# Row lists by products of zeros and ones, and rows gathered and scattered block by block, in a mixture-of-experts layer

### What does this kernel compute?

```python
x = x + mla(layernorm(x))
x = x + ffn(layernorm(x))

def ffn(x):                      # cut to what matters here
    x = x + grouped_attention(rms(x, ln_w)) @ wo
    h = rms(x, ff_ln_w)          # 2048 tokens x 256
    topv, topi = top_k(h @ wg, 4)
    weights = zeros(2048, 16).at[token, topi].set(softmax(topv))
    a = silu(h @ w1[e]) * (h @ w3[e])        # for every expert e, 256 x 256
    return x + sum_e (a @ w2[e]) * weights[:, e]
```

### What was edited?

The table holds only the expert of each step, and TensorE alone reads it, one register load a step into a named register that the later product with w2 uses again. `sorted_rows` and its zero fills are gone: SyncE stores `h` in the order of the tokens (`h_rows`, row 0 of zeros). For each of 79 steps VectorE and TensorE work out which (token, choice) stands in each of the 128 places: `rows_of` marks a pair's place within its block, times the pair's number, `blocks_of` marks its block, and the product of the two sums to the pair's number. From that come `token_row` and `out_row`. During the blocks GpSimd gathers each block's rows from `h_rows` and scatters its results to `expert_rows`, which stands in the order of tokens and choices. The combine reads it in order, in six parts, into the room of `w13[1]`. The last six experts of w2 load during the routing, since their room holds scratch tiles until then.

```diff
-BLOCKS = B * S * TOPK // P + E
+BLOCKS = (B * S * TOPK + E * (P - 1)) // P
...
 def route(...):
+        rows_of = w13[0][:, 8:16].rearrange("p e k h -> p (e k h)").rearrange("p (n r) -> p n r", r=P)
+        blocks_of = [sb(f"blocks_of{r}", [P, PART, EVEN], F32R) for r in range(2)]
...
         @block.sync
+            def store(g):
+                sp.wait_ge(h_done, U * (g + 1))
+                sp.dma_start(h_rows[1:].rearrange("(t p) d -> p t d", p=P)[:, U * g:U * g + U, :], h[:, U * g:U * g + U, :]).then_inc(h_stored, 16)
...
+            sp.wait_ge(blocks_done, 2 * GROUPS)
...
+            sp.dma_start(*w2_last).then_inc(w2_loaded, 16)
+            sp.wait_ge(h_stored, 16 * GROUPS)
+            sp.wait_ge(w2_loaded, 16)
         @block.gpsimd
...
-            for g in range(GROUPS):
-                wait_alone(pool, slot_done, g + 1, passed)
-                for n in range(U * TOPK * g, U * TOPK * (g + 1)):
-                    nc.gpsimd.indirect_dma_start(out=sorted_rows, out_offset=bass.IndirectOffsetOnAxis(ap=slot[:, n:n + 1], axis=0),
-                                                 in_=h[:, n // TOPK, :], in_offset=None).then_inc(scattered, 16)
-            pool.wait_ge(scattered, 16 * TILES * TOPK)
...
         @block.tensor
+            for c in range(2 * GROUPS):
+                pe.wait_ge(rows_done, c // 2 + 1)
+                pe.wait_ge(blocks_done, c + 1)
+                for n in range(PART):
+                    last = nc.tensor.matmul(ps_found[c // GROUPS], rows_of[:, PART * c + n, :], blocks_of[c % 2][:, n, :],
+                                            start=(c % GROUPS == 0 and n == 0), stop=(c % GROUPS == GROUPS - 1 and n == PART - 1))
+                last.then_inc(blocks_read, 1)
...
         @block.scalar
-            for g in range(GROUPS):
-                exps(g)
-                if g + 1 < GROUPS:
-                    copies(g + 1)
-                split_hi(g)
+            for g in range(1, GROUPS):
+                copies(g)
+            split_hi(0)
+            split_hi(1)
+            act.wait_ge(shifted_done, 1)
+            nc.scalar.activation(shifted[:], shifted[:], ACT.Exp).then_inc(exped, 1)
+            act.wait_ge(blocks_read, 2 * GROUPS)
+            split_hi(2)
+            split_hi(3)
...
         @block.vector
             def place_rows(g):
...
-                then(nc.vector.scalar_tensor_tensor(out=slot_f[:], ...
-                nc.vector.tensor_copy(slot[:, U * TOPK * g:U * TOPK * (g + 1)], slot_f[:]).then_inc(slot_done, 1)
+                then(nc.vector.tensor_copy(rank_int[:], rank[:, mine]))
+                then(nc.vector.tensor_scalar(rank_int[:], rank_int[:], P - 1, None, ALU.bitwise_and))
+                then(nc.vector.tensor_copy(in_block[:, mine], rank_int[:]))
+                nc.vector.tensor_tensor(edge[:, mine], rank[:, mine], in_block[:, mine], ALU.subtract)
+                for n in range(CHOICES * g, CHOICES * (g + 1)):
+                    last = nc.vector.tensor_scalar(rows_of[:, n, :], row_number[:], in_block[:, n:n + 1], out_number[:, n:n + 1],
+                                                   ALU.is_equal, ALU.mult)
+                last.then_inc(rows_done, 1)
...
+            def place_blocks(g):
+                mine = slice(CHOICES * g, CHOICES * (g + 1))
+                then(nc.vector.tensor_tensor(picked, hot[:, mine, :], across(skipped[:], CHOICES), ALU.mult))
+                then(nc.vector.tensor_reduce(chosen[:], picked, AX_X, ALU.add))
+                then(nc.vector.scalar_tensor_tensor(out=edge[:, mine], in0=chosen[:], scalar=float(P), in1=edge[:, mine], op0=ALU.mult, op1=ALU.add))
+                for half in range(2):
+                    c = 2 * g + half
+                    part = slice(PART * c, PART * (c + 1))
+                    if c >= 2:
+                        dve.wait_ge(blocks_read, c - 1)
+                    nc.vector.tensor_tensor(blocks_of[half][:], along(edge[:, part], EVEN), across(starts[:], PART), ALU.is_equal)\
+                        .then_inc(blocks_done, 1)
...
-            def gather_rows(g):
...
+            choose(0)
+            choose(1)
+            place_rows(0)
+            choose(2)
+            place_rows(1)
+            choose(3)
...
+            place_rows(2)
+            lengths()
+            place_rows(3)
             for g in range(GROUPS):
-                gather_rows(g)
-            split_lo(GROUPS - 1)
+                place_blocks(g)
+            experts_of_blocks()
+            split_lo(0)
+            row_lists()
+            split_lo(1)
+            gate()
+            split_lo(2)
+            split_lo(3)

 def experts_sorted(...):
+        parts = [(0, 4), (4, 8), (8, 12), (12, 14), (14, 15), (15, 16)]
...
         @block.sync
+            for g in range(B):
+                if g:
+                    sp.wait_ge(x1_added, g)
+                sp.dma_start(x1[:], x1_groups[g]).then_inc(x1_loaded, 16)
+            for c in range(BODY_E):
+                sp.wait_ge(y_stored[c], 16 * len(range(c, BLOCKS, BODY_E)))
+            sp.wait_ge(up, BLOCKS)
+            results = expert_rows[1:CAP * TOPK + 1].rearrange("(t p k) d -> p t (k d)", p=P, k=TOPK)
+            for n, (t0, t1) in enumerate(parts):
+                sp.dma_start(taken[:, t0:t1], results[:, t0:t1]).then_inc(taken_done[n], 16)
...
         @block.gpsimd
-            for n in range(TILES * TOPK):
...
-                nc.gpsimd.indirect_dma_start(out=taken[n % GATHERS][:], out_offset=None, in_=expert_rows,
...
+            def gather(s):
+                if s >= BODY_E:
+                    wait_alone(pool, x_turned, s - BODY_E + 1, passed)
+                nc.gpsimd.indirect_dma_start(out=rows[s % BODY_E][:], out_offset=None, in_=h_rows,
+                                             in_offset=bass.IndirectOffsetOnAxis(ap=token_row[:, s:s + 1], axis=0))\
+                    .then_inc(rows_loaded[s % BODY_E], 16)
+
+            def scatter(s):
+                wait_alone(pool, y_done, s + 1, passed)
+                nc.gpsimd.indirect_dma_start(out=expert_rows, out_offset=bass.IndirectOffsetOnAxis(ap=out_row[:, s:s + 1], axis=0),
+                                             in_=y[s % BODY_E][:], in_offset=None).then_inc(y_stored[s % BODY_E], 16)
+
+            for s in range(AHEAD):
+                gather(s)
+            for s in range(BLOCKS):
+                if s + AHEAD < BLOCKS:
+                    gather(s + AHEAD)
+                if s < B:
+                    pool.wait_ge(x1_loaded, 16 * (s + 1))
+                    xr = x_res[:, NT * s:NT * s + NT, :].rearrange("p t d -> p (t d)")
+                    nc.gpsimd.tensor_tensor(xr, xr, x1[:], ALU.add).then_inc(x1_added, 1)
+                if s >= 2:
+                    scatter(s - 2)
+            scatter(BLOCKS - 2)
+            scatter(BLOCKS - 1)
         @block.tensor
+            named = [pe.alloc_register(f"ex_expert{c}") for c in range(BODY_E)]
+            def load_expert(i, c):
+                entries = table[0:1, 0:BODY_E * TRIPS].rearrange("o (i c) -> o i c", c=BODY_E)
+                pe.reg_load(named[c], entries[0:1, i, c:c + 1])
...
-                    mine = named(pe, 0, 0, 0, c, E) if first else named(pe, 0, 4, j, c, E)
-                    if not first or c >= 2:
-                        older = named(pe, 0, 0, 0, c - 2, E) if first else named(pe, 0, 2, j, c, E)
+                    load_expert(i, c)
...
 def build(...):
-        fills = [(sorted_rows[CAP * e:CAP * e + CAP].rearrange("(p r) d -> p r d", p=P), zeros) for e in range(E)]
+        fills = [(h_rows[0:1], mask[0:1, 0:D])]
```

More of the change, by code:

```diff
@@ L1259, in route @@
[L1259 to L1264, removed]
@@ L1265, in route @@
-        cells = picked
-        gather_f = sb("gather_f", [P, U * TOPK])
+        ff_w, h = sb("ff_w", [P, D]), sb("h", [P, TILES, D])
+        room = w2[:, 10:16].rearrange("p e k d -> p (e k d)")
+        hot, h_now, before, picked, behind, edge, logits = (
+            room[:, a:a + n] for a, n in ((0, 1024), (1024, 1024), (2048, 272), (2320, 256), (2576, 256), (2832, 64), (2896, 64)))
+        hot, picked, behind, before = (t.rearrange("p (n e) -> p n e", e=E) for t in (hot, picked, behind, before))
@@ L1267, in route @@
+        counts, n_blocks, skipped, upto_e, below = (sb(n, [P, E]) for n in ("counts", "n_blocks", "skipped", "upto_e", "below"))
+        done_e, expert = sb("done_e", [P, 1]), sb("expert", [P, 1])
+        number, token_int = sb("number", [P, BLOCKS]), sb("token_int", [P, BLOCKS], I32)
+        rows_of = w13[0][:, 8:16].rearrange("p e k h -> p (e k h)").rearrange("p (n r) -> p n r", r=P)
+        blocks_of = [sb(f"blocks_of{r}", [P, PART, EVEN], F32R) for r in range(2)]
         ps_t = [psum(f"ps_t{u}") for u in range(U)]
@@ L1287, in _ @@
                                  hbm[name].rearrange("(n e) (k p) h -> n p (e k) h", e=4, p=P)[g]).then_inc(w_loaded[g], 16)
+            def store(g):
+                sp.wait_ge(h_done, U * (g + 1))
```

(195 more changed lines are left out.)

173 lines of the change are left out of this document (72 added, 101 removed).

### What does the profiler show before the change?

One profiled execution on the slowest core, in us unless ns is written; L12 is line 12 of the kernel. 1 busy time (PEld: TensorE's weight loads), 2 busy tenths in 40 slices (PEclk: granted clock), 3 DMA queues, 4 the chain that ended last, 5 costly groups with the idle time before them and its releaser, 6 DMA issues. The chain is left out here.

```text
span 2506.8 us, 50009 instructions
## 1 busy us (share of the span) xinstructions
PE 2096.3 (84%) x13222; PEld 1635.0 (65%) x13223; DVE 1485.5 (59%) x4487; ACT 1259.8 (50%) x3705; POOL 1026.4 (41%) x1578
## 2 busy tenths in 40 slices
PE   7769999999999999856799999999999951699950
PEld 5447877777787787645577777777777650466630
DVE  2456666666666666467666666767667654233333
ACT  2336666666666666434466565656565651233310
POOL 0134444444444444355455555555555447200026
PEclk9979999999999999978899999999999975799985
DMA  7169300000000000055300100100100052322224
GB/s 199 49 190 344 121 13 10 0 0 21 2 0 13 10 0 0 32 186 197 108 17 15 33 15 17 31 17 15 33 13 19 32 169 98 101 80 80 81 77 129
DMA packets 126812, 160.79 MB, mean 64 GB/s; under 512 B 14896, under 2 KB 108848, under 8 KB 125744
## 3 DMA queue, kind: packets, MB, share of 16 engines
q1 hardware_dynamic: 120624, 143.50, 18.2%
q0 software_dynamic: 6144, 16.79, 2.1%
HBM read 81.08 MB, written 79.17 MB: 64 GB/s over the span
## 5 line engine op out<-in xcount | busy, mean ns | idle before, releaser
L614 POOL TENSOR_SCALAR la_probs<-la_probs,la_inverse 128x512 f32<-128x512 f32 (+3 forms) x512 | 263.5, 535 | 371.5 <-DVE la_inverse L910 371.5
L614 POOL TENSOR_SCALAR ga_probs<-ga_probs,ga_inverse 128x512 f32<-128x512 f32 (+3 forms) x512 | 263.5, 535 | 250.5 <-DVE ga_inverse L910 248.3
L902 DVE CUSTOM_DVE_ANT_0 la_probs<-la_ps_s,mask 128x512 f32<-128x512 f32 (+3 forms) x512 | 240.6, 489 | 201.7 <-PE la_ps_s L676 189.5
L805 ACT ACTIVATE ga_probs<-ga_probs,ga_neg_max 128x512 f32<-128x512 f32 (+3 forms) x512 | 284.5, 556 | 123.6 <-DVE ga_neg_max L902 123.5
L902 DVE CUSTOM_DVE_ANT_0 ga_probs<-ga_ps_s,mask 128x512 f32<-128x512 f32 (+3 forms) x512 | 235.4, 486 | 164.3 <-PE ga_ps_s L676 163.4
L805 ACT ACTIVATE la_probs<-la_probs,la_neg_max 128x512 f32<-128x512 f32 (+3 forms) x512 | 285.7, 558 | 69.3 <-DVE la_neg_max L902 69.1
L676 PE MATMUL la_ps_s<-la_keys,la_qt_hi 128*128 128x512 f32 (+3 forms) x1024 | 259.8, 341 | 8.5 <-DMA la_keys<-scratch_lk 4.3
L601 POOL TENSOR_TENSOR ga_q_tok<-ga_rot_a,ga_rot_b 128x512 f32<-128x512 f32 x128 | 163.8, 1280 | 151.3 <-DVE ga_rot_b L885 151.3
L691 PE MATMUL ga_ps_t<-ident,ga_probs 128*128 128x128 f32 x1280 | 208.0, 277 | 1.9 <-ACT ga_probs_t L814 0.9
L676 PE MATMUL ga_ps_s<-ga_keys,ga_qt_hi 128*128 128x512 f32 (+3 forms) x512 | 181.9, 368 | 31.0 <-DVE ga_neg_max L902 16.2
L691 PE MATMUL la_ps_t<-ident,la_probs 128*128 128x128 f32 x1280 | 202.1, 273 | 1.8 <-POOL la_probs L614 0.8
(11 more groups left out here) (284 smaller groups left out, 5360.0 us busy)
## 6 DMA issues: line engine op xcount, KB each, us to landing
scratch_sorted_rows<-mask SPq DMA_DIRECT2D x16, 2048.0 KB, 17.1
ex_rows<-scratch_sorted_rows SPq DMA_DIRECT2D x80, 128.0 KB, 2.0
scratch_expert_rows<-ex_y SPq DMA_DIRECT2D x80, 128.0 KB, 1.7
ga_keys<-scratch_fk SPq DMA_DIRECT2D x34, 256.0 KB, 2.6
scratch_fk<-w SPq DMA_DIRECT2D x8, 1024.0 KB, 4.8
w_lo<-in_L_ffn_w SPq DMA_DIRECT2D x8, 1024.0 KB, 11.9
ga_q_src<-scratch_fq SPq DMA_DIRECT2D x5, 1024.0 KB, 4.7
ga_values<-scratch_fv SPq DMA_DIRECT2D x34, 128.0 KB, 2.0
```

What stands on the lines that cost most here:

```text
L614: last = nc.gpsimd.tensor_scalar(pr, pr, inverse[k % P_RING][:, c:c + 1], 1.0, ALU.mult, ALU.mult)
L805: last = nc.scalar.activation(pr, pr, ACT.Exp, scale=-1.0, bias=neg_max[k % P_RING][:, q:q + 1], accum_out=total[k % P_RING][:, SUM_COL[q] ...
L902: nc.vector.tensor_tensor_reduce(out=probs[k % P_RING][:, P_OFF[q]:P_OFF[q] + nk], in0=ps_s[(3 * k + n) % 2][:, col:col + nk], in1=mask[:, ...
```

### How long did it take before?

| | before |
|---|---|
| time, median of 3 runs | 2507.9 us (2506.78 to 2508.26) |
| the profiled execution: time, span of the trace | 2508.59 us, 2506.8 us |
| PE busy | 2096.3 us (84%) |
| DVE busy | 1485.5 us (59%) |
| ACT busy | 1259.8 us (50%) |
| POOL busy | 1026.4 us (41%) |
| last gather of the combine starts | 2500.2 us |
| first and last product of a block with w1 and w3 start | 2147.3 us, 2412.7 us |

### What was predicted before the run?

Routing was taken as bound by GpSimd's scatters, the blocks by TensorE, the combine by 64 issues and landings alternating with additions. Savings of 20 + 14 + 43 = 77 us gave 2431 us, between 2402 and 2462.

### Did it help?

Run time went down by 3.7%.

| | before | after |
|---|---|---|
| time, median | 2508.1 us (2506.8 to 2510.5) | 2413.9 us (2413.8 to 2418.0) |
| ratio, 95% interval | | 0.9627 (0.9611 to 0.9644) |
| span of the profiled execution | 2506.8 us | 2412.1 us |
| last addition of the attention starts | 2028.8 us | 2028.6 us |
| first transposes of the blocks start | 2145.6 us | 2122.7 us |

The change saves 94.2 us; the two spans differ by 94.7 us. The traces put it in three places: the first transposes start 22.9 us earlier, the blocks from there to the last products with w2 take 248.9 instead of 271.2 us (22.3 us less), and the end after them takes 40.5 instead of 90.0 us (49.5 us less).

A forecast was written before the change was run, and what follows sets the result against it.

The forecast's parts named there:

- The combine, 43 us forecast: End of the kernel: reading results in order instead of 64 indirect issues cuts 90 us to 47 us, 43 us saved.
- the term for the additions: Combine: VectorE's additions of 0.48 us each take 31 us in all, with the read in order under them.
- The last scatter: Start of the end, before the combine's first part: about 5 us.
- the last store: Close of the combine: a store of 3 us, part of the 47 us end.
- the forecast's 312 GB/s: Combine: 8.4 MB read in order at this rate take 27 us, under the additions.
- The routing, 20 us forecast: Before the blocks: GpSimd's scatters go, VectorE builds the lists instead, and 20 us are saved.
- 26 of the 47 us: Routing: of VectorE's 47 us idle before the blocks, some 26 are refilled by new work and held-up splits.
- the 8 us for weight splits held up by TensorE's products: Routing: TensorE's 64 products hold up the last weight splits by about 8 us.
- The blocks, 14 us forecast: Blocks: one register load fewer gives back half of 22.4 us idle, 11 us; the 80th block gives 3 us.
- One block fewer, 79 for 80, 3 us forecast: Blocks: dropping the 80th block gives back 3 us.
- GpSimd pacing the blocks: Blocks, strongest way to slower: 2.2 us per indirect issue, 4.4 us a step, about 2530 us; slower had chance 0.03.
- The zero fills, forecast at next to nothing: Fills of the sorted rows that fall away: they were hardly waited for.

### Why was the prediction right, and where its sums were off?

The kernel is faster by 94.2 us (2508.1 to 2413.9 us) because GpSimd's indirect issues no longer stand alone on the path at two places, the routing and the combine, and because TensorE no longer loads a second expert's number into a register in each step, with its range checks, which held up the blocks. The main cause is the end: with 64 gathers put back there, at 1.29 us each, the kernel took 2468.1 us, 54 us more. With 64 scatters put back into the routing it took 2453.8 us, 40 us more; with the lists that replace them VectorE ends 17.7 us later than before, so only part of the 40 us is a gain. With two range-checked register loads a step it took 2436.6 us, 22.7 us more. The forecast of 2431 us, with 77 us saved, had these three places and the direction right; at each of the three the gain came out larger.

- **The combine, 43 us forecast, 49.5 measured.** The step was that GpSimd's pace of issues sets the end, and that a read in order hides under VectorE's additions. That holds: after the first part had landed, 7.9 us, the additions ran without a gap. Off was the term for the additions: 31 us was 64 times the 0.48 us of one, but where nothing kept them apart one ended every 0.40 us, and all 64 took 26.2 us. The last scatter, 4.1 us for a forecast 5, and the last store, 2.2 for 3, are the rest. The read hid under them while the transfers ran at 406 GB/s; at the forecast's 312 GB/s its 27 us would have been as long as the additions.
- **The routing, 20 us forecast, 22.9 measured.** The step was that the scatters go and VectorE's new work refills 26 of the 47 us in which it had stood idle before the blocks. Both ends of that were off. VectorE ends 17.7 us later, and not 26. It is busy 75.5 us here and was 54.8 before, about 21 us more, where the forecast had 18: the 64 products of 128x128 that mark the rows took 0.34 us each by their records and 16.7 us together, and not 13. But the 8 us for weight splits held up by TensorE's products, for which the forecast had no row, did not come: ScalarE's splits did wait 29.1 us for those products, VectorE's own ran without a wait, and VectorE's idle time in the stretch fell from 16.6 to 13.6 us. In return the forecast had nothing between VectorE's end and the blocks, and the first transposes start 4.6 us after it, when GpSimd's first gather has landed. The errors nearly cancelled, and the total says little about any of them.
- **The blocks, 14 us forecast, 22.3 measured; this is the step that failed.** It said that of two register loads a step, taking out one gives back half of the 22.4 us of idle time before the transposes. It gave back all of it: a block takes 3.01 instead of 3.29 us. The idle time was not the sum of two equal loads. One load a step, with or without range checks, took 2413.9 and 2414.0 us; a second load without checks 2419.5 us; two with checks 2436.6 us, with the blocks at 271.0 us as before the change (271.2 us). These times fit a load that is hidden behind the products ahead of it, with what goes beyond that paid; the trace has no row of the loads themselves, so that much is inferred. The Trainium skill, "Perfetto Trace Analysis", section "Sequencer Loop", says that an engine's sequencer pushes engine instructions into a queue, and starts executing control instructions in microcode; the case agrees in so far as the time before the transposes is put down to issue, 16.0 us in 180 with two checked loads and none in the changed kernel.
- **One block fewer, 79 for 80, 3 us forecast.** It does not show: with two checked loads 79 blocks took 271.0 us, and 80 took 271.2 before. GpSimd alternates its additions of x1 with the gathers, and the eighth block's transposes start 27.1 us after the first one's, 25.1 before. That takes 2 of the 3 us back.
- **GpSimd pacing the blocks, the way to a slower kernel.** The forecast had it happen at 2.2 us for each indirect issue. It does not: a step has a gather of 0.97 us and a scatter of 1.00 us, each with about 0.3 us of issue, 2.6 us in all, under the 3.0 us of a block. The margin is 0.4 us, and it hangs on these lengths: beside VectorE's weight splits, with the scatters put back into the routing, single issues took 1.97 us, and by these numbers two of that length with 0.3 us each would make about 4.5 us a step.
- **The zero fills, forecast at next to nothing.** The 33.5 MB that no longer fill `sorted_rows` with zeros save nothing that can be seen: the attention ends at 2028.6 instead of 2028.8 us.

### What carries over to other kernels?

An indirect transfer of 128 rows costs GpSimd about 1.27 us here; where 64 of them stood alone on the path they cost 80 us, and under a loop of 3 us a step two of them were free. So the place to move them is the stage that another engine bounds, and the order to store results in is the one in which the next stage can read them with a few large transfers. Small idle times of an engine before each step need not divide by the number of instructions that cause them: with one load none of the 22.4 us was left, and the second alone brought 4 us, or 22 with the checks, so take out one and measure before pricing the rest.

### What did the runs show of the hardware beyond that?

Some of GpSimd's issues took longer beside VectorE's work on tiles in SBUF. With the scatters put back into the routing, an issue took 0.96 us from 2118.5 us on, when VectorE had stopped, and 1.61 us in the mean of the 19 that began between 2083 and 2118.5 us, when VectorE compared and split tiles. Four of them, from the timeline (start, length):

```profile
2102.25 0.96 POOL L1355 DMA_INDIRECT scratch_sorted_rows<-rt_h,rt_slot  x1 [0.30 <-issue]
...
2104.78 4.84 POOL L1355 DMA_INDIRECT scratch_sorted_rows<-rt_h,rt_slot  x1 [0.31 <-issue]
...
2116.28 1.96 POOL L1355 DMA_INDIRECT scratch_sorted_rows<-rt_h,rt_slot  x1 [0.30 <-issue]
2118.54 0.96 POOL L1355 DMA_INDIRECT scratch_sorted_rows<-rt_h,rt_slot  x1 [0.30 <-issue]
```

VectorE's splits, 1.2 us each and two tiles of SBUF read, run from 2097.6 to 2102.2, from 2104.2 to 2108.8 and from 2109.4 to 2118.6 us. In the kernel before, whose splits ran in four groups, five scatters took 1.92 to 1.97 us, all of them beside splits, and most of the others 0.96 us. The Trainium skill, "SBUF — State Buffer", section "SBUF: two separate sides", says that VectorE and GpSimd share a pair of ports, which one of them holds alone for a whole instruction, and that an operation of VectorE with two inputs in SBUF takes part in this only against an operation of GpSimd that reads SBUF. The times agree with it in so far as the issue of 4.84 us covers nearly the whole second run of splits, and most of the longer ones exceed 0.96 us by less than one split. But no run here took VectorE's work away alone, so the cause is not shown. In the blocks, where VectorE reads PSUM in every operation, the issues stayed at 0.97 and 1.00 us.

The end moved data faster than the 312 GB/s that the forecast took from the attention's last stretch: 8.92 MB from 2378 to 2400 us, 406 GB/s in the mean, most of it the read in order, which is contiguous over 4 KB for each partition and tile; the first two stores of the output fall into it too.
